# Expert attention: a spaced order of the work, its first chunk inside the projection, and a shorter routing with four groups on ScalarE

**Trace summary.** How to read it: one execution, slowest core, us unless ns; L and a number is a source line. 1 busy time by engine, 2 the same in 40 slices (tenths; PEclk the granted TensorE clock), 3 DMA queues, 4 the chain that set the end, 5 groups by cost and what they waited for, 6 DMA issues and landing times.

```text
span 1356.8 us, 18935 instructions
## 1 busy us (share of the span) xinstructions
PE 1063.0 (78%) x5250; PEld 802.7 (59%) x5250; DVE 866.6 (64%) x2538; ACT 476.2 (35%) x985; POOL 393.8 (29%) x436
## 2 busy tenths in 40 slices
PE   2458665478698899589878986759989778988895
PEld 1235433346587889356556664448889745566565
DVE  4878766778788698354355336869788745335522
ACT  2224281134244344323333323424444433322330
POOL 3515633116556465000000006636556400000000
PEclk9758975659899899699989997969999889988998
DMA  5000000000000000000000000000000000000002
GB/s 191 0 0 0 1 0 0 0 0 1 0 1 1 1 1 1 0 0 1 1 0 1 0 1 1 0 0 1 1 1 1 1 1 1 1 0 0 1 1 62
DMA packets 6336, 9.49 MB, mean 7 GB/s; under 512 B 624, under 2 KB 4720, under 8 KB 6000
## 3 DMA queue, kind: packets, MB, share of 16 engines
q1 hardware_dynamic: 6256, 8.58, 1.9%
HBM read 6.48 MB, written 2.10 MB: 6 GB/s over the span
## 4 chain that ended last, share of the span: by engine, by line
issue 26%; PE 24%; DVE 5%; POOL 2%; ACT 2%; DVEq 0%; POOLq 0%; ACTq 0%
PE PS L716 6%; PE PS L814 5%; PE PS L848 4%; PE PS L778 2%; DVE acc L1600 1%; PE PS L840 1%; PE PS L802 1%; PE PS L803 1%; PE PS L698 1%; POOL X L490 1%; POOL xn L487 1%; POOL xn L484 1%; PE PS L823 1%; PE PS L832 0%; PE PS L764 0%
## 5 line engine op out<-in xcount | busy, mean ns | idle before, releaser
L716 PE MATMUL PS<-wqkv_h,xt_h 128*128 128x384 f32 x512 | 187.2, 366 | 22.4 <-DVE acc L1596 11.0
L1101 ACT ACTIVATE prod<-PS,gate_s 128x192 f32<-128x192 f32 x384 | 140.8, 419 | 176.5 <-PE PS L716 174.1
L1600 DVE SCALAR_TENSOR_TENSOR acc<-PS,gate_s,acc 128x192 f32<-128x192 f32 x512 | 183.1, 405 | 8.4 <-PE PS L716 7.9
L716 PE MATMUL PS<-wqkv_l,xt_h 128*128 128x384 f32 x512 | 176.6, 345 | 0.0
L716 PE MATMUL PS<-wqkv_h,xt_l 128*128 128x384 f32 x512 | 176.6, 345 | 0.0
L1143 ACT ACTIVATE p_t<-PS 128x512 f32<-128x512 f32 (+3 forms) x160 | 83.8, 533 | 192.7 <-PE PS L805 100.5
L814 PE MATMUL PS<-p_t,qkv 128*65 128x512 f32 (+3 forms) x320 | 149.6, 552 | 0.0
L848 PEld LDWEIGHTS PS<-late,mx_s 128*128 128x128 f32 x1024 | 134.4, 196 | 15.8 <-issue 9.6
L1648 DVE TENSOR_REDUCE row_max<-PS 128x1 f32<-128x512 f32 (+3 forms) x160 | 93.6, 606 | 74.8 <-PE PS L781 37.0
L1678 DVE TENSOR_TENSOR mx_s<-PS,att_t 128x512 f32<-128x512 f32 x128 | 87.0, 687 | 83.9 <-PE PS L840 83.5
L848 PE MATMUL PS<-late,mx_s 128*128 128x128 f32 x1024 | 137.0, 280 | 0.0
(11 more groups left out here) (264 smaller groups left out, 2044.8 us busy)
## 6 DMA issues: line engine op xcount, KB each, us to landing
out_dram<-X SPq DMA_DIRECT2D x1, 2048.0 KB, 8.7
raw<-wqkv_dram SPq DMA_DIRECT2D x1, 1536.0 KB, 6.5
late<-late_dram SPq DMA_DIRECT2D x1, 1088.0 KB, 8.7
raw<-split_dram SPq DMA_DIRECT2D x1, 896.0 KB, 8.8
early<-early_dram SPq DMA_DIRECT2D x1, 745.5 KB, 4.4
w_gx<-w_in_dram SPq DMA_DIRECT2D x8, 1.0 KB, 4.0
w_ga<-w_a_dram SPq DMA_DIRECT2D x8, 1.0 KB, 2.3
X<-x_dram SPq DMA_DIRECT2D x2, 0.5 KB, 9.9
```

What stands on the lines that cost most here:

```text
L716: last = nc.tensor.matmul(bank(4 + g % RING)[:, 0:2 * QKV], x_part[:, par, tok], w_part[:, cols], start=(m == 0), stop=(m == 2))
L1101: nc.scalar.activation(prod[:, t % 2, 2 * m + h, :], bank(4 + g % RING)[:, h * QKV:(h + 1) * QKV], ACT.Copy, scale=gate_s[:, par, t, e:e + ...
L1600: last = v.scalar_tensor_tensor(acc[:, q, h, :], y, weight, acc[:, q, h, :], ALU.mult, ALU.add)
```

**Timings so far.**

| what | value |
|---|---|
| time, median of 3 runs | 1361.95 us (1360.3 to 1363.26) |
| the profiled execution | 1358.65 us, span 1356.8 us |
| PE busy | 1063.0 us, 78% of the span |
| DVE busy | 866.6 us, 64% |
| ACT busy | 476.2 us, 35% |
| POOL busy | 393.8 us, 29% |
| mean granted PE clock | 0.872 |

**Computes.**

```python
rw = gating(h)                       # 16 weights per token: logits, relu, fallback to the top two, masked softmax
q = einsum('bte,bted->btd', rw, einsum('btc,ecd->bted', h, q_proj))      # k, v in the same way
scores = where(causal, einsum('bqd,bkd->bqk', q, k) / 8, -inf)
attn = einsum('bqk,bkd->bqd', softmax(scores), v)
mixed = attn[:, :, None, :] * rw[..., None]
x = x + 0.5 * einsum('bted,edc->btc', mixed, o_proj)
```

**Patch.**

- In the projection ACT takes four groups (0, 2, 4, 6) and DVE four; POOL has one more addition per tile. The routing has fewer and merged instructions, in 12 steps in place of 15.
- Each event of the attention gets a place on a line of estimated PE time, and the list is sorted by it. `max` of the next chunk begins 5 units after its `prep`, and the end of `prep` on DVE is an event of its own (`low`).
- `prep`, `max` and `nm` of chunk 0 and `prep` of chunk 1 stand between the last four tiles of the projection. PSUM banks of the attention are renumbered for that.
- The maxima of four tiles are transposed by one matmul and laid out by DVE on four rows of `q_max`; before, four transposes and an ACT copy did that.
- The gates that are spread are no longer divided by the softmax sum: POOL splits them once for all tiles, and the reciprocal sum is applied when the output is added to x. `sum` moves to the end of a chunk's output and `rw` to the start of its attention.

```diff
-ACT_GROUPS = (0, 2, 5)
+ACT_GROUPS = (0, 2, 4, 6)
...
+PE_COST = {"prep": 0.9, "low": 0.0, "max": 0.23, "nm": 0.22, "st": 0.46, "pv": 0.86, "sum": 0.9, "rw": 0.9, "bc": 0.23, "og": 0.87}
+OUT_FROM = 4.5
+PREP_AT = 0.8
+PREP_ROW_END = 10.7
+LOW_FROM = 2.7
+MAX_FROM = 5.0
+MAX_UNTIL = 4.5
+NM_FROM = 3.0
...
+def spaced(events, start, end):
+    total, done, out = sum(PE_COST[e[0]] for e in events), 0.0, []
+    for e in events:
+        out.append((start + (end - start) * done / total, e))
+        done += PE_COST[e[0]]
+    return out
...
+EARLY = [("prep", 0, 0), ("low", 0, 0)] + maxima(0) + [("nm", 0, 0), ("prep", 1, 0), ("low", 1, 0)]
...
+        main, out, late = attention(c), outputs(c - 1) if c else [], [] if last else maxima(c + 1)
+        total = sum(PE_COST[e[0]] for e in main + out + late) + 2.0
+        row_end = (c + 1) % PER_ROW == 0
+        placed = spaced(main, 0.0, total) + spaced(out, OUT_FROM, total) + [(0.0, ("rw", c, 0))]
+        if not last:
+            after_prep = PREP_ROW_END if row_end else PREP_AT
+            start = after_prep + MAX_FROM if c else 0.0
+            end = max(total - MAX_UNTIL, start + 1.0)
+            placed += spaced(late, start, end) + [(max(total - NM_FROM, end), ("nm", c + 1, 0))]
+            placed += [] if c == 0 else [(after_prep, ("prep", c + 1, 0)), (after_prep + LOW_FROM, ("low", c + 1, 0))]
+        order += [e for _, e in sorted(placed, key=lambda p: p[0])]
...
-SHARED_BANKS = (6, 7)
+SHARED_BANKS = (0, 1)
... POOL, gather
-                    own.did(nc.gpsimd.tensor_tensor(prod[:, q, 2:4, :], prod[:, q, 2:4, :], prod[:, q, 4:6, :], ALU.add))
+                    for part in (4, 6):
+                        own.did(nc.gpsimd.tensor_tensor(prod[:, q, 2:4, :], prod[:, q, 2:4, :], prod[:, q, part:part + 2, :], ALU.add))
... POOL, after the last tile
+                pool.wait_ge(sem("gates_ready", s), REP[s] + 1)
+                high = rw_s[:, :, 0:E]
+                own.did(nc.gpsimd.tensor_copy(high.bitcast(F32R), gate[:, :, :]))
+                nc.gpsimd.tensor_tensor(rw_s[:, :, 2 * E:3 * E], gate[:, :, :], high, ALU.subtract).then_inc(sem("rw_ready", s), 1)
... PE
-                main(CHUNKS - 1, 1, False)
-                pe.wait_ge(sem("qkv_done", s), after(N0 + TILES - 1))
+                project(CHUNKS - 1, 1, 0)
+                prep(0, 0)
+                project(CHUNKS - 1, 1, 1)
+                project(CHUNKS - 1, 1, 2)
+                maximum(0, 0)
+                maximum(0, 1)
+                project(CHUNKS - 1, 1, 3)
+                maximum(0, 2)
+                maximum(0, 3)
+                negated(0, 0)
+                prep(1, 0)
... PE, negated
-                    for t in range(CT):
-                        last = nc.tensor.transpose(bank(shared_bank(("nm", c, n)))[0:HD + 1, t * P:(t + 1) * P], neg_max[:, c % 2, t, 0:HD + 1], ident[:, :])
+                    nc.tensor.matmul(bank(shared_bank(("nm", c, n)))[0:CT, 0:P], neg_max[:, c % 2, :], ident[:, :], start=True, stop=True).then_inc(sem("nmt_done", s), 1)
... DVE, weigh
-                    own.did(v.tensor_tensor(rw_s[:, par, :, 0:E].bitcast(F32R), gate[:, CT * c:CT * (c + 1), :], weight, ALU.mult))
-                    then(v.tensor_tensor(rw_f[:, :, :], gate[:, CT * c:CT * (c + 1), :], weight, ALU.mult))
-                    v.tensor_tensor(rw_s[:, par, :, 2 * E:3 * E], rw_f[:, :, :], rw_s[:, par, :, 0:E], ALU.subtract).then_inc(sem("rw_ready", s), 1)
+                    own.did(v.tensor_scalar(inv_sum[:, c % 2, :], inv_sum[:, c % 2, :], 0.5, None, ALU.mult))
... DVE, add
-                    add_to_x(s, c, c % 2, bank(5), 0.5)
+                    for t in range(CT):
+                        x = X[:, CT * c + t, :]
+                        last = v.scalar_tensor_tensor(x, bank(5)[:, t * D:(t + 1) * D], inv_sum[:, c % 2, t:t + 1], x, ALU.mult, ALU.add)
... DVE, route
-                ROUTE_STEPS = 15
-                ROUTE = 1 + CT + 5 + 3 + 5 + 3 + 1
+                ROUTE_STEPS = 12
+                ROUTE = 1 + CT + 3 + 2 + 2 + 1 + 1 + 2 + 2 + 2
```

More of the change, by code:

```diff
@@ L81, in counted, with attention @@
     return REP[s] * CHUNKS, REP[s] * TILES
-PE_COST = {"prep": 0.9, "max": 0.23, "nm": 0.9, "st": 0.46, "pv": 0.85, "sum": 0.2, "rw": 0.9, "bc": 0.23, "og": 0.87}
+PE_COST = {"prep": 0.9, "low": 0.0, "max": 0.23, "nm": 0.22, "st": 0.46, "pv": 0.86, "sum": 0.9, "rw": 0.9, "bc": 0.23, "og": 0.87}
 PV_LAG = 2
 BC_AHEAD = 2
[L89 to L99, removed]
+OUT_FROM = 4.5
[11 more added lines that the diff above has]
+    return out
+def attention(c):
+    events = []
+    for k in range(key_tiles(c) + PV_LAG):
+        events += [("st", c, k)] if k < key_tiles(c) else []
+        events += [("pv", c, k - PV_LAG)] if k >= PV_LAG else []
+    return events
 def outputs(c):
-    events = [("sum", c, 0), ("rw", c, 0)]
+    events = []
     for g in range(E // 2 + BC_AHEAD):
@@ L107, in outputs @@
         events += [("og", c, g - BC_AHEAD)] if g >= BC_AHEAD else []
-    return events
+    return events[:-2] + [("sum", c, 0)] + events[-2:]
 def maxima(c):
-    return [("max", c, u) for u in range(unit_count(c))] + [("nm", c, 0)]
+    return [("max", c, u) for u in range(unit_count(c))]
+EARLY = [("prep", 0, 0), ("low", 0, 0)] + maxima(0) + [("nm", 0, 0), ("prep", 1, 0), ("low", 1, 0)]
 def schedule():
-    order = [("prep", 0, 0)] + maxima(0) + [("prep", 1, 0)]
+    order = list(EARLY)
     for c in range(CHUNKS):
[L119 to L134, removed]
+        last = c + 1 == CHUNKS
+        main, out, late = attention(c), outputs(c - 1) if c else [], [] if last else maxima(c + 1)
[9 more added lines that the diff above has]
+        order += [e for _, e in sorted(placed, key=lambda p: p[0])]
     order += outputs(CHUNKS - 1)
@@ L319, in program @@
         top = sb("top", [P, CT])
-        neg_max = sb("neg_max", [P, 2, CT, SIDE])
-        inv_sum = sb("inv_sum", [P, CT])
+        neg_max = sb("neg_max", [P, 2, CT])
+        inv_sum = sb("inv_sum", [P, 2, CT])
         sum_s = sb("sum_s", [HD + 1, 2, CHUNK])
@@ L442, in experts @@
                 own.settle()
-                for tile, value in ((rw_s[:, :, :, :], 0.0), (rw_t[4 * E:P, :, :].bitcast(F32), 0.0), (neg_max[:, :, :, :], 0.0), (k_one[HD:HD + 1, :].bitcast(F32), 1.0), (qkv[:, :, QKV:VONE], 1.0)):
+                for tile, value in ((rw_s[:, :, :], 0.0), (rw_t[4 * E:P, :, :].bitcast(F32), 0.0), (k_one[HD:HD + CT, :].bitcast(F32), 1.0), (qkv[:, :, QKV:VONE], 1.0)):
                     own.did(nc.gpsimd.memset(tile, value))
@@ L464, in chunk @@
                             normalised(s, c + 2, par)
-                with own.loop(0, CHUNKS // 2 - 1, 4 * CT) as i:
+                with own.loop(0, CHUNKS // 2 - 1, 6 * CT) as i:
                     for par in range(2):
@@ L470, in experts @@
                     chunk(CHUNKS - 2 + par, par, False)
+                pool.wait_ge(sem("gates_ready", s), REP[s] + 1)
+                high = rw_s[:, :, 0:E]
+                own.did(nc.gpsimd.tensor_copy(high.bitcast(F32R), gate[:, :, :]))
+                own.settle()
+                nc.gpsimd.tensor_tensor(rw_s[:, :, 2 * E:3 * E], gate[:, :, :], high, ALU.subtract).then_inc(sem("rw_ready", s), 1)
             def heads(s):
@@ L762, in prep @@
                     shared_left(("prep", c, n))
+                    pe.wait_ge(sem("qkv_done", s), after(N0 + CT * (c + 1) - 1))
                     for t in range(CT):
@@ L795, in scores @@
                         pe.wait_ge(sem("qm_ready", s), nth(s, ("nm", c, 0)))
+                    if c == 0 and k == 0:
+                        pe.wait_ge(sem("qkv_done", s), after(N0 + TILES - 1))
                     if nth(s, ("st", c, k)) > 2:
@@ L851, in project_out @@
                     last.then_inc(sem("og_done", s), 1)
-                for kind, c, n in ORDER:
-                    if kind != "add":
+                pe.wait_ge(sem("xt_lo", s), after(C0 + CHUNKS - 1))
+                pe.wait_ge(sem("lg_copied", s), after(C0 + CHUNKS - 1))
+                project(CHUNKS - 1, 1, 0)
[9 more added lines that the diff above has]
+                prep(1, 0)
+                for kind, c, n in ORDER[len(EARLY):]:
+                    if kind not in ("low", "add"):
                         {"prep": prep, "max": maximum, "nm": negated, "st": scores, "pv": values, "sum": sums, "rw": weights,
@@ L1102, in products, with prep @@
                                                  scale=gate_s[:, par, t, e:e + 1]).then_inc(sem("prod_done", s), 1)
+                def prep(c, n):
+                    act.wait_ge(sem("qkt_done", s), nth(s, ("prep", c, n)))
+                    both = bank(shared_bank(("prep", c, n)))
+                    cols = slice((c % PER_ROW) * CHUNK, (c % PER_ROW + 1) * CHUNK)
+                    nc.scalar.activation(q_two[0:HD, c % 2, :], both[0:HD, :], ACT.Copy).then_inc(sem("prep_hi", s), 1)
```

(99 more changed lines are left out.)

42 lines of the change are left out of this document (18 added, 24 removed).

**Outcome.** Change in run time: -4.5%.

The changed kernel took 1298.26 us (median of 4 runs, 1295.94 to 1301.96) against 1361.36 us before (median of 4): a ratio of 0.9548, with a 95% interval of 0.9523 to 0.9573. It is 63 us faster. The profiled execution took 1295.94 us, its span 1293.9 us.

The account below looks back on a forecast made before the run. PE was taken to bound the kernel, waiting on DVE in the projection and on copies in the attention. Projection 6, start 11, body 18 and tail 3 us make 38 us per stage, 76 us in all: 1286 us, between 1252 and 1324.

Parts of the forecast that it names:

- the body of the attention: Attention after its start: maxima placed later and one matmul for four transposes, less new waits, save 18 us per stage.
- the projection: Projection of each expert stage: PE's wait for DVE's accumulation mostly goes, but PE has little left to give; 6 us per stage.
- the early start: Start of the attention: chunk 0's serial chain, placed between the last projection tiles, saves 11 us per stage.
- the tail: End of each expert stage: the earlier gates shorten it by about 3 us per stage.
- The mechanism of the forecast: Attention body: maxima beginning five units after `prep` hide most of PE's 22.0 us wait for copies, eight times up to 3.2 us.
- the single matmul: Attention body: one matmul in place of four transposes saves about 0.7 us per chunk.
- the untried order: Attention body: the new order of events brings new waits, set against the savings within the 18 us per stage.
- The step that failed: Projection: one group in eight to ACT and shorter routing take about a fifth off DVE, 26 us; 6 us per stage counted.
- The slower case that the forecast named: Fixed order stalls every chunk, POOL's longer chain every tile: 1 us per tile, 2 us per chunk, about 1375 us; slower 0.05.

**Why the total came close and its terms did not.**

The forecast was 38 us per stage, 76 us in all, for 1286 us; the kernel took 1298.26 us. Of the three places, the body of the attention and its start paid by the mechanism forecast, and the projection paid nothing. That the total came within 13 us is in part luck: the body paid 7 to 8 us per stage more than was forecast for it, and that made up for about half of what the projection, the early start and the tail paid less.

**The main cause: PE no longer waits in the attention for the copies between a chunk's transposes and its maxima.** The forecast gave the body 18 us and the tail 3 us per stage; together they measured 26.6 and 28.1 us, of which the tail, from the last probabilities times v to the last output group, is 1.8 us in either stage (3 us forecast). Before the change this wait was 18.8 us in seven places of each attention. When, in the changed kernel, the maxima alone were put back right behind the transposes, it took 1346.7 us: 48.5 us of the 63 us were lost, and PE waited 45.7 us for ACT's last copy of k in twelve places where it had not waited at all. The new list with that one edit is not the old list: it has twelve waits of 3.8 us where the old had fourteen of 2.7 us. So 48.5 us is the worth of the distance in the new list, and not exactly in the old.

The mechanism of the forecast was right. The term that it did not have is PE's own speed behind a wait. Of the 26.6 and 28.1 us, 15.5 and 15.9 us are idle time of PE, and 11.1 and 12.2 us are busy time: 224.5 and 227.1 us before, 213.4 and 214.9 us after, at a mean grant of 0.93 and 0.92, then 0.97 and 0.96. With the maxima put back, busy time and grant are as before (223.9 and 226.8 us, 0.93 and 0.91). Fewer instructions explain little of it (an estimate: busy time multiplied by the mean grant is 209 us before and 207 us after in the first stage): the single matmul saved 1.7 us per stage (4.4 us of transposes, now 2.7 us), 0.2 us per chunk in place of the 0.7 us forecast. Around one such wait of 2.7 us, in the first attention of before, the windows are:

```profile
core 0: us, PE busy (x) PEld busy (x) DVE busy (x) ACT busy (x) POOL busy (x), PEclk, DMA share, GB/s
606.00:608.00 2.00, 0.37 (x2) 0.00 (x0) 0.88 (x2) 1.95 (x4) 0.00 (x0) 1.00 0.00 0
608.00:610.00 2.00, 0.92 (x3) 0.57 (x4) 1.11 (x2) 0.85 (x2) 0.00 (x0) 1.00 0.00 0
610.00:612.00 2.00, 2.00 (x7) 1.15 (x6) 0.87 (x2) 0.00 (x0) 0.00 (x0) 0.50 0.00 0
612.00:614.00 2.00, 2.00 (x7) 1.11 (x6) 0.71 (x2) 1.19 (x2) 0.00 (x0) 0.64 0.00 0
614.00:616.00 2.00, 2.00 (x8) 1.31 (x7) 1.50 (x4) 0.19 (x1) 0.00 (x0) 1.00 0.03 8
```

PE is busy for 1.29 of 4 us. Then the grant (PEclk) is 0.50, the lower of its two levels (1.2 GHz), for 2 us, 0.64 on the mean of the next two, and 1.00 again after that. The waits that the untried order brought stayed small: 5.4 us in the second attention for a PSUM bank that is read later.

**The early start was right, and slightly overpriced.** The forecast gave 11 us per stage for placing chunk 0's chain between the last projection tiles. The gap from the last group to the first scores fell from 13.1 and 12.6 us to 4.9 us, so 8 us per stage; its work inside the projection costs 1.2 and 2.5 us of that. With the chain put back behind the projection the kernel took 1313.4 us, 15.1 us more over both stages. What was overlooked is a rest of 4.9 us: POOL is busy for 3.96 us of it, mostly adding up the last tile, for which the scores wait.

**The step that failed: that one group less and a shorter routing take about a fifth off DVE, so that PE's wait goes and 6 us per stage are won.** DVE's busy time in the first projection rose from 144.7 to 147.8 us. The group that left did take 21 us of sums along, where 26 us were forecast (90.2 + 23.4 us of accumulation before, 69.4 + 23.4 us after). But the routing, with fewer instructions, came to cost more (summed over its groups of instructions, which overlap a little, from about 47 to about 64 us): the product that makes the gates went from a mean of 304 to 786 ns in that projection, the copy of the gates in the loop from 179 to 888 ns. And its last step now falls behind the last group of a chunk. ACT, which handles the first group of the next chunk, waited for the gates 35.9 us in 15 places, up to 2.4 us, and PE up to 1.2 us behind it. In place of -6 us the projections measured +1.1 and +6.1 us. Not all of that is the new projection's doing: behind the new attention, with three groups and the old routing put back, they took 171.7 and 172.8 us, against 173.5 and 173.4 us with the change as made. So the new projection costs 1.8 and 0.6 us; why the old one took 5.5 us longer than before in the second stage is explained only in part, by the 2.5 us of chunk 0's chain. The timeline of the changed kernel at such a place:

```profile
480.91 2.10 POOL L463 TENSOR_TENSOR prod<-prod 128x384 f32<-128x384 f32 x2
...
482.12 0.98 DVE L1592 TENSOR_TENSOR gate_s<-g,gc 128x64 f32<-128x64 f32 x1
...
483.25 0.88 DVE L1594 COPY gate<-gate_s 128x64 f32 x1 [0.15 <-DVE gate_s L1592]
483.29 1.35 ACT L1128 ACTIVATE prod<-PS,gate_s 128x192 f32<-128x192 f32 x4 [2.43 <-DVE gate_s L1592]
...
484.07 0.44 PE L733 MATMUL PS<-wqkv_h,xt_h 128*128 128x384 f32 x1 [1.22 <-ACT prod L1128]
```

POOL's pair of additions begins before the product on DVE, which ends at 483.10 us, shortly after the pair (483.01 us). ACT had been idle for 2.43 us, and PE follows after 1.22 us.

The parts were told apart by four kernels that differ in these two things alone. With three groups and the old routing the kernel took 1294.2 us, with three and the new 1310.0 us, with four and the old 1282.7 us, with four and the new, the change as made, 1298.3 us. So the fourth group was worth 12 us and the new routing cost 16 us, each to within some 5 us. With four groups and the old routing the projections took 167.0 us in either stage, 4.7 and 5.8 us less than with three: the 6 us forecast came from the fourth group alone, and the shorter routing took them back. Ending the new routing two groups earlier gave 1283.5 us, with ACT's waits for the gates gone: with four groups the loss was in where its steps stand, not in their number. That run also took the stretched product out of POOL's way (224 ns), so it doesn't say how the 15 us are split between the two.

**The slower case that the forecast named** did not come. It held that POOL's longer chain would hold back every tile by 1 us, and that PE would wait for POOL's late gates or for DVE by 2 us per chunk. POOL's busy time in the first projection did rise, from 95.4 to 125.0 us, but with this chain kept and only the old routing put back the kernel took 1282.7 us, 11.5 us less than with the shorter chain: the chain by itself did not hold the tiles back, and the gates that came late were DVE's. In the body PE waited 1.4 us in all for POOL's gates. The price named for this case doesn't come out of its parts either: 64 tiles at 1 us and 16 chunks at 2 us are 96 us more than 1286 us, so 1382 us and not 1375 us.

**What to carry to other kernels.**

An engine that works through its queue in order needs distance in the list between what it hands to other engines and what it needs back from them; five units of the list's estimated PE time were worth 48 us here, without one instruction less, and nearly half of that was PE running slower behind its waits (busy time 22 us longer over both stages). A chain of small steps that is spread between other work is only cheap where its last step lands ahead of its reader, so look at who reads the result first, and in which slot. Count instructions last: after such a change read the mean length of the small ones again, since here fewer instructions, at other places beside a busier POOL, took longer than the many had.

**What the runs showed of the hardware.**

**DVE's instructions with two operands in SBUF, and some copies, stretched to about 1 us beside POOL's additions.** The product of 128x4 values took a mean of 150 ns in the changed kernel and 785 ns in the first projection of the kernel with three groups on ACT and the new routing, the same instruction at another place. The sums that read PSUM stayed at 405 to 409 ns in every kernel, and the sum of the gates over the experts at 205 to 221 ns. This is observed side by side; no run here isolates it. The Trainium skill, page "SBUF — State Buffer", section "Who interferes with whom", says that a DVE instruction with two inputs in SBUF contends with a POOL instruction that reads SBUF, since its second input comes through a read interface that the two share. Of DVE's two-port modes, which it says a copy can enter, it says that whoever issues first holds the shared pair and the other "fully blocks". The timelines agree: the ends of the stretched DVE instructions lie within 0.1 us of POOL's (product 483.10 and addition 483.01 us in the changed kernel; 456.26 and 456.24 us in the one with three groups and the new routing).

**DVE's loop had idle stretches of 4 us that the shorter loop lost.** In the timeline of before, at the edge of its projection loop:

```profile
463.71 0.74 DVE L1596 SCALAR_TENSOR_TENSOR acc<-PS,gate_s,prod 128x192 f32<-128x192 f32 x2 [4.04 <-issue]
...
464.51 0.69 PE L716 MATMUL PS<-wqkv_h,xt_h 128*128 128x384 f32 x1 [3.37 <-DVE acc L1596]
464.99 0.52 PE L716 MATMUL PS<-wqkv_l,xt_h 128*128 128x384 f32 x1
```

DVE waits 4.04 us for nothing that the profile shows, and PE 3.37 us behind it; then PE ran its matmuls at 0.52 us each, against 0.34 us at full clock (the granted clock from 464.5 to 473 us was 0.50, the lower level). The kernel before has three such stretches, 11.0 us in all, and with the new attention, three groups and the old routing there are three of 10.4 us. The changed kernel has none, and neither has the one with four groups and the old routing, nor the one with three groups and the new routing. One queue of instruction loads has more packets where the stretches are, on the pages of before, of the changed kernel, of four groups with the old routing, and of three groups with the new:

```profile
q14 instruction: 49, 0.40, 0.1%
```

```profile
q14 instruction: 29, 0.24, 0.1%
```

```profile
q14 instruction: 30, 0.25, 0.1%
```

```profile
q14 instruction: 40, 0.33, 0.1%
```

With the new attention, three groups and the old routing there are 50.

The Trainium skill, page "Runtime: NRT & Kernel Launch", section "Instruction fetch mechanics", says that a taken branch to a target outside the two loaded blocks of instructions has to fetch it first. The 49 and 50 packets with the stretches against 29 to 40 without agree with that; that this queue is DVE's, and that a fetch is what DVE waited for, is not shown. With the old routing it is the fourth group on ACT, which takes eight accumulations per chunk out of DVE's loop, that removes the stretches, so a part of its gain there may be theirs. With the new routing neither kernel has any, and the fourth group gains 11.8 us all the same, so they are hardly all of it.
